# First attention's probabilities made transposed on TensorE, and a reordered second attention, in a one-layer perceiver kernel

## Chip, cores and metric

One core of a Trainium2 chip runs the program. The metric is the device time of one execution in microseconds (us). Three timed runs of the kernel before have a median of 82.4 us; in the shares below, its profiled execution stands for itself.

## What is computed

One layer on 128 rows of x with 256 features, in float32, with 16 heads of 16 features. First each row picks the one row of a context of 12544 rows that has the highest score. Keys and values for a softmax attention over the 128 picked rows come from there. Then a second attention follows without softmax, with a causal mask and a decay per head and row, and a linear layer whose weight has a low-rank part.

```python
# x = x + xattn(layernorm(x), ctx)
qp = einsum('bld,ed->ble', q, Wq)
idx = argmax(einsum('bld,bmd->blm', qp, kv), axis=-1)
mem = take_along_axis(kv, idx[..., None], axis=1)
mk, mv = split(einsum('bld,ed->ble', mem, Wkv), 2, axis=-1)
logits = einsum('bhld,bmd->bhlm', qh, mk) * scale      # one key and value for all heads
out = einsum('bhlm,bmd->bhld', softmax(logits), mv)    # then @ Wc.T
# x = x + attn(layernorm(x))
scores = einsum('bhqd,bhkd->bhqk', q, k) * causal * gamma ** row
out = einsum('bhqk,bhkd->bhqd', scores, v)             # then @ Wo.T + bo
# x = x + ffn(layernorm(x))
ffn = h @ W.T + b + h @ (up_aux @ (lora_up @ (lora_down @ down_aux))).T
```

## The kernel before

The program is written engine by engine: each of SyncE (SP), GpSimd (POOL), ScalarE (ACT), TensorE (PE) and VectorE (DVE) has its own list of instructions, which it works through in order, and semaphores tie them together. So the order of the text on an engine is its queue, and an instruction that waits holds up all that stands behind it.

The context is streamed in 26 units; PE scores each against the queries (line 480, some units as three products of split halves), VectorE finds maximum and place (681, 670), and GpSimd gathers the best row of each query (312). PE transposes the gathered rows and makes the key `mk_t` (scaled by -1/4, so that a minimum is the largest logit), repeated over all 128 partitions, and the value `mv_one`.

**First attention (lines 525 to 570).** `qp_one` holds the queries twice for each feature half c, each time with every second head of 16 features set to zero. The 128 partitions are four strips g of 32, so a product on one strip with one of the two versions e gives one head: the 16 heads are (g, c, e). The loop of line 528 goes strip by strip, four heads each. Every product has the queries as rows and the 128 memories as columns. VectorE takes the minimum of each row (723), ScalarE the exponential with that minimum as bias, one head at a time, with the row's sum into `den` (402). PE transposes the 16 probability tiles (540), VectorE and ScalarE copy them to `probs_t` (731, 407), and PE multiplies by the value into 32 output columns for each strip (556). The reciprocal is taken of 128x16 sums (734), widened to 256 columns (736, 410), transposed by PE (563), copied (738, 412) and multiplied with the heads (742). The output product (569) has the weight as its other side, and 257 columns, the last for the mean.

**Second attention (572 to 627).** VectorE adds x, makes the variance (639), GpSimd the inverse root (301). PE makes the normalised rows transposed (575), then q for both halves and k for both halves (583). q of half 0 and k of half 0 are finished by VectorE (756, 759), those of half 1 by ScalarE (418, 421). The scores (591) are strip products of 256 columns, masked by VectorE (766). v is made by PE (598) and gets its bias and its split into `v_one` on VectorE (777). The heads (613) are again 32-column products; VectorE multiplies by the decay (782). The output is made twice, as rows (621) and transposed (625), the latter on top of `x1c_bo` turned by a product with the identity (618).

**The end.** The last linear product (632) waits for the two halves of `x2c_t`; VectorE makes y from it (796), and two stores, one from SP's and one from ScalarE's queue, write 64 rows each (271, 428).

PE's clock is kept up with products on a tile of zeros (`keep_warm`, line 435), so many at each place as `WARM` has:

```python
WARM = {"x": 14, "norm_0": 1, "copy": 3, "lora": 5, "gather": 8, "mem": 3, "key": 0, "exp": 2, "divide": 2,
        "norm_1": 14}
```

## Time and profile before

| | us |
|---|---|
| Median of three timed runs | 82.4 (81.77 to 83.6) |
| The profiled execution | 81.92 |
| Its span | 80.2 |
| Mean granted clock of TensorE in it | 0.979 |
| First logit product (531) starts | 53.12 |
| Last product with the reciprocal (742) ends | 62.69 |
| The last store is issued | 77.55 |

Times inside the execution count from the start of its span. The difference between span and execution lies outside what the profiler shows. In the profile PE is matrix products, PEld the loading of their stationary side. A float32 product appears as two records, a transpose as one. Busy PE is not PE at its peak, since the ends of products are modelled.

### The profile page before, as it was taken

The page shows a single profiled execution, that of the slowest core. Times are in us where ns is not written, and L with a number is a line of the kernel's source. Part 1 is how long each engine was busy: PE and PEld are TensorE (multiplying, and loading weights), DVE is VectorE, ACT ScalarE, POOL GpSimd, SP SyncE. Part 2 cuts the span into 40 slices and gives each one's busy share as a digit, 9 for nine tenths or more (in the row PEclk, how much of TensorE's full clock was granted, in tenths as well). Part 3 has the DMA queues.
Part 4 walks back from the last instruction along what each step waited for, and adds up shares of the span by engine and source line. Part 5 has one row for each costly group of instructions (what it writes and reads, how often), then busy time and mean ns, then how long its engine had stood idle before and what let it go on. Part 6 is the DMA issues. An engine that isn't in the chain of part 4 may idle for free.

```text
span 80.2 us, 1223 instructions
## 1 busy us (share of the span) xinstructions
PE 73.6 (92%) x403; PEld 49.2 (61%) x403; DVE 55.8 (70%) x142; ACT 28.7 (36%) x81; POOL 36.5 (46%) x73
## 2 busy tenths in 40 slices
PE   4999999999999999999999999599998979989930
PEld 3666443465567467585857556399885769558810
DVE  0437688788989889998998975429666445593720
ACT  5110022328052255553222993119994004400100
POOL 5820007479989989999950009760000063000200
PEclk9999999999999999999999999999569999999999
DMA  0999999999999999999980001100000000000002
GB/s 9 290 324 351 386 409 417 421 417 403 417 405 411 413 400 417 393 372 321 384 303 34 0 0 22 43 4 8 0 0 0 0 0 0 8 0 0 0 0 65
DMA packets 5255, 15.73 MB, mean 196 GB/s; under 512 B 1099, under 2 KB 1505, under 8 KB 5121
## 3 DMA queue, kind: packets, MB, share of 16 engines
q1 hardware_dynamic: 5120, 15.46, 51.2%
q0 software_dynamic: 48, 0.13, 0.6%
q10 hardware_dynamic: 80, 0.07, 0.3%
q8 instruction: 3, 0.05, 0.3%
q14 instruction: 4, 0.02, 0.1%
HBM read 15.53 MB, written 0.13 MB: 195 GB/s over the span
## 4 chain that ended last, share of the span: by engine, by line
PE 77%; DVE 12%; DMA 4%; issue 3%; POOL 1%; DVEq 0%
PE twin L480 45%; PE twin L435 7%; DMA mem<-in_ctx_rows,best_row 4%; PE twin L531 3%; PE twin L540 3%; DVE at L670 3%; DVE top L681 2%; PE twin L583 2%; PE twin L591 2%; PE twin L556 2%; PE twin L613 2%; PE twin L454 1%; PE twin L632 1%; DVE ctx_sb L766 1%; DVE ctx_sb L731 1%
## 5 line engine op out<-in xcount | busy, mean ns | idle before, releaser
L308 POOL TENSOR_TENSOR ctx_lo<-ctx_sb,ctx_hi 128x1024 fp32r<-128x1024 f32 x11 | 26.0, 2378 | 10.6 <-ACT ctx_hi L356 10.6
L480 PE MATMUL twin<-ctx_sb,qp_t 128*128 128x512 f32 (+1 forms) x60 | 24.7, 553 | 0.1
L681 DVE MAX8 top<-twin 128x8 f32<-128x512 f32 (+1 forms) x26 | 17.1, 659 | 3.5 <-PE twin L480 3.5
L356 ACT ACTIVATE ctx_hi<-ctx_sb 128x1024 fp32r<-128x1024 f32 x11 | 11.7, 1060 | 21.6 <-DMA ctx_sb<-in_ctx_units 20.5
L670 DVE FIND_INDEX8 at<-top,twin 128x8 uint32<-128x512 f32 (+1 forms) x26 | 17.1, 659 | 0.0
L480 PEld LDWEIGHTS twin<-ctx_sb,qp_t 128*128 128x128 f32 x60 | 11.2, 189 | 9.5 <-issue 7.0
L435 PE MATMUL twin<-idle 128*128 128x256 bf16 x69 | 12.4, 318 | 1.1 <-DVE idle L641 1.1
L301 POOL TENSOR_TENSOR rstd<-var_eps,neg_half 128x1 f32<-128x1 f32 x3 | 1.7, 560 | 19.4 <-DVE var_eps L639 19.0
L480 PE MATMUL twin<-ctx_hi,qp_hi 128*128 128x512 f32 x22 | 9.7, 524 | 0.0
L435 PEld LDWEIGHTS twin<-idle 128*128 128x128 bf16 x69 | 7.4, 113 | 3.7 <-DVE idle L641 1.1
L480 PE MATMUL twin<-ctx_hi,qp_lo 128*128 128x512 f32 x22 | 6.9, 394 | 0.0
L480 PE MATMUL twin<-ctx_lo,qp_hi 128*128 128x512 f32 x22 | 6.8, 390 | 0.0
L480 PEld LDWEIGHTS twin<-ctx_hi,qp_hi 128*128 128x128 f32 x22 | 4.1, 189 | 3.8 <-issue 3.6
L402 ACT ACTIVATE ctx_sb<-twin,logit_min 128x128 f32<-128x128 f32 x16 | 5.6, 403 | 1.0 <-DVE logit_min L723 1.0
L480 PEld LDWEIGHTS twin<-ctx_lo,qp_hi 128*128 128x128 f32 x22 | 4.1, 188 | 1.0
L480 PEld LDWEIGHTS twin<-ctx_hi,qp_lo 128*128 128x128 f32 x22 | 4.1, 188 | 1.0
L312 POOL DMA_INDIRECT mem<-in_ctx_rows,best_row x1 | 1.2, 1180 | 7.0 <-DVE best_row L699 7.0
L402 ACT ACTIVATION_READ_ACCUMULATOR ctx_sb<-twin,logit_min 128x1 f32 x16 | 3.9, 243 | 0.0
L540 PE MATMUL twin<-ident,ctx_sb 128*128 128x128 f32 x16 | 3.6, 369 | 0.0
L766 DVE TENSOR_TENSOR ctx_sb<-twin,causal 128x256 f32<-128x256 f32 x8 | 2.8, 413 | 0.9 <-PE twin L591 0.9
L723 DVE TENSOR_REDUCE logit_min<-twin 128x4 f32<-128x512 f32 (+1 forms) x5 | 2.7, 581 | 1.0 <-PE twin L531 0.9
L731 DVE COPY ctx_sb<-twin 128x512 f32<-128x512 f32 (+1 forms) x4 | 2.5, 625 | 1.4 <-PE twin L540 1.4
(129 smaller groups left out, 79.5 us busy)
## 6 DMA issues: line engine op xcount, KB each, us to landing
ctx_sb<-in_ctx_units SPq DMA_DIRECT2D x23, 512.0 KB, 13.5
w_sb<-in_weights SPq DMA_DIRECT2D x1, 1536.0 KB, 12.5
ctx_sb<-in_ctx_last SPq DMA_DIRECT2D x2, 256.0 KB, 15.8
row_bias_sb<-in_row_bias SPq DMA_DIRECT2D x1, 384.0 KB, 10.1
wq_sb<-in_wq SPq DMA_DIRECT2D x1, 256.0 KB, 2.8
ctx_sb<-in_ctx_first SPq DMA_DIRECT2D x1, 256.0 KB, 3.3
x_sb<-in_x SPq DMA_DIRECT2D x1, 128.0 KB, 2.2
da_sb<-in_down_aux SPq DMA_DIRECT2D x1, 100.0 KB
```

Source lines behind the costliest of these rows:

```text
L308: pool.tensor_tensor(ctx_lo[:, i % SLOTS, 0:KC * UNITS[u]], ctx_of(u), ctx_hi[:, i % SLOTS, 0:KC * UNITS[u]].bitcast(F32), ALU.subtract).t ...
L356: act.activation(ctx_hi[:, i % SLOTS, 0:KC * UNITS[u]], ctx_of(u), ACT.Copy).then_inc(ctx_hi_done, 1)
L402: act.activation(probs[:, g, j * L:(j + 1) * L], ps[:, (j - first) * L:(j - first + 1) * L], ACT.Exp, bias=logit_min[:, g, j:j + 1], scale ...
L435: pe.matmul(ps[:, 0:256], idle[:, 0:P], idle[:, :], start=True, stop=True)
L480: last = pe.matmul(bank[u % BANKS][:, 0:UNITS[u]], query[:, k, :], part[:, k * UNITS[u]:(k + 1) * UNITS[u]], start=(m == 0), stop=(m == n ...
L531: last = pe.matmul(ps[:, (j - first) * L:(j - first + 1) * L], qp_one[strip, j // PAR, j % PAR, :], mk_t[strip, :], start=True, stop=True)
L540: last = pe.transpose(probs_t_ps[g][j], probs[:, g, j * L:(j + 1) * L], ident[:, :])
L670: dve.max_index(at8[:, t, :], top8[:, t, :], scores_of(t)).then_inc(segment_read, 1)
L681: dve.max(top8[:, t, :], scores_of(t)).then_inc(top8_done, 1)
L723: dve.tensor_reduce(logit_min[:, g, first:end], ps[:, 0:(end - first) * L].rearrange("p (j m) -> p j m", m=L), AX_X, ALU.min).then_inc(log ...
L731: dve.tensor_copy(probs_t[:, g, 0:width], bank[1 + g][:, 0:width]).then_inc(probs_t_by_dve, 1)
L766: dve.tensor_tensor(scores2[:, g, pair].rearrange("p (e l) -> p e l", e=PAR), scores2_ps[c][g].rearrange("p (e l) -> p e l", e=PAR), causa ...
```

## The change

- **Logits twice.** The products of queries and keys are made as before, but half by half and alternating between the strips of a pair, into banks whose pairs VectorE reduces as one (512 columns each, four times). The minima go into a tile of zeros, PE turns it (`min_to_rows`), and ScalarE or VectorE copies it to `min_t`. The logits are made a second time, transposed (`logits_t`, keys as rows), and a product with a selecting tile `take_min` of 0 and -1 subtracts the minimum from every column (`shift_by_min`). ScalarE then takes four exponentials of 128x512, which are `probs_t` at once. The 16 transposes and their copies are gone.
- **Denominators by PE.** `ones_one`, built like `mv_one`, sums the probabilities over the keys for all 16 features of a head. The reciprocal is taken of these 128x128 tiles from PSUM, twice; widening, transposes and copies of it are gone.
- **Second attention.** q and k alternate by half; q's two halves are finished by VectorE, k's by ScalarE. v's bias comes by a product with one row, ahead of the norm; ScalarE splits v. The two identity products stand between the others, and the two outputs alternate by k.
- **The end.** The last product, y and the stores go by halves of the columns.
- `WARM` loses "exp", "divide" has 4 and "norm_1" 10. GpSimd gets five memsets ahead of the first inverse root, and `take_min` behind the gather. VectorE makes `row_is` where `bq_one` was made.

The diff, cut to its core:

```diff
-WARM = {... "key": 0, "exp": 2, "divide": 2, "norm_1": 14}
+WARM = {... "key": 0, "divide": 4, "norm_1": 10}
...
+        logits_ps = [[bank[b][:, 0:PAR * L] for b in half] for half in ((4, 5, 6, 7), (0, 1, 2, 3))]
+        min_t_ps = [bank[b][:, PAR * L:(PAR + 1) * L] for b in (7, 3)]
+        heads_ps, den_ps = [bank[b][:, 0:L] for b in (4, 0)], [bank[b][:, 0:L] for b in (5, 1)]
...
 SP
-            sp.dma_start(out[0:L // 2, :], y[0:L // 2, :]).then_inc(y_out, 16)
+            sp.dma_start(out[:, 0:P], y[:, 0:P]).then_inc(y_out, 16)
...
 POOL
+            pool.memset(logit_min[:, :, :], 0.0).then_inc(logit_min_zeros, 1)
+            for e in range(PAR):
+                pool.memset(ones_one[:, e, DH * e:DH * (e + 1)], 1.0).then_inc(ones_one_done, 1)
+                pool.memset(ones_one[:, e, DH * (1 - e):DH * (2 - e)], 0.0).then_inc(ones_one_done, 1)
...
+            pool.wait_ge(row_is_done, 1)
+            for e in range(PAR):
+                pool.tensor_scalar(take_min[:, e, :], ones[:, :], row_is[:, e:e + 1], -1.0, ALU.mult, ALU.mult).then_inc(take_min_done, 1)
             pool.memset(v_one[:, :, :], 0.0).then_inc(v_zeros, 1)
...
 ACT
-                    act.activation(probs[:, g, j * L:(j + 1) * L], ps[:, (j - first) * L:(j - first + 1) * L], ACT.Exp,
-                                   bias=logit_min[:, g, j:j + 1], scale=-1.0,
-                                   accum_out=den[:, j // PAR, g, j % PAR].unsqueeze(1)).then_inc(probs_done, 1)
+            act.wait_ge(min_t_in_psum, 1)
+            act.activation(min_t[:, 0, :], min_t_ps[0], ACT.Copy).then_inc(min_t0_done, 1)
+            for c in range(KC):
+                for pair in range(PAR):
+                    act.wait_ge(shifted_in_psum, c * GROUPS + PAR * (pair + 1))
+                    act.activation(probs_t[:, c, pair, :].rearrange("p (g n) -> p g n", g=PAR), of_pair(c, pair),
+                                   ACT.Exp, scale=-1.0).then_inc(probs_t_done, 1)
...
+                act.wait_ge(k_in_psum, c + 1)
+                act.activation(k_t[:, c, :], k_ps[c], ACT.Identity, bias=col_bias_sb[:, 1, c:c + 1]).then_inc((k0_done, k1_done)[c], 1)
...
+            act.wait_ge(v_in_psum, 1)
+                act.activation(heads_of(v_one[:, e, :]), heads_of(v_ps), ACT.Copy).then_inc(v_done, 1)
...
 PE
+            for c in range(KC):
+                if c == 1:
+                    pe.wait_ge(mv_done, PAR)
+                for pair in range(PAR):
                     for e in range(PAR):
+                        for g in range(PAR * pair, PAR * (pair + 1)):
+                            last = pe.matmul(logits_ps[c][g][:, e * L:(e + 1) * L], qp_one[strip_of(g), c, e, :], mk_t[strip_of(g), :],
+                                             start=True, stop=True)
+            def logits_t(c, g):
+                pe.matmul(logits_ps[c][g], mk_t[strip_of(g), :], qp_one[strip_of(g), c, :, :].rearrange("p e l -> p (e l)"),
+                          start=True, stop=False)
+            def min_to_rows(c):
+                pe.wait_ge(logit_min_done, PAR * (c + 1))
+                pe.transpose(min_t_ps[c], logit_min[:, c, :], ident[:, :]).then_inc(min_t_in_psum, 1)
+            def shift_by_min(c, pair):
+                for e in range(PAR):
+                    for g in range(PAR * pair, PAR * (pair + 1)):
+                        last = pe.matmul(logits_ps[c][g][:, e * L:(e + 1) * L], take_min[strip_of(g), e, :],
+                                         min_t[strip_of(g), c, :], start=False, stop=(e == PAR - 1))
+            pe.wait_ge(logit_min_done, 1)
+            for g in range(PAR):
+                logits_t(0, g)
+            min_to_rows(0)
+            logits_t(0, PAR)
+            pe.wait_ge(take_min_done, PAR)
+            pe.wait_ge(min_t0_done, 1)
+            shift_by_min(0, 0)
+            logits_t(0, GROUPS - 1)
+            shift_by_min(0, 1)
+            min_to_rows(1)
+            for g in range(GROUPS - 1):
+                logits_t(1, g)
+            pe.wait_ge(min_t1_done, 1)
+            shift_by_min(1, 0)
+            logits_t(1, GROUPS - 1)
+            shift_by_min(1, 1)
+            for c in range(KC):
+                pe.wait_ge(probs_t_done, (c + 1) * PAR)
+                for ps, left, done in ((den_ps, ones_one, den_in_psum), (heads_ps, mv_one, heads_in_psum)):
+                    for e in range(PAR):
+                        for g in range(GROUPS):
+                            last = pe.matmul(ps[c][strip_of(g), :], left[:, e, :], ...)
+                    last.then_inc(done, 1)
...
+            pe.matmul(v_ps, ones[0:1, :], bv_row[0:1, :], start=True, stop=False)
...
-            for ps, name, done in ((q_ps, "attn_q", q_in_psum), (k_ps, "attn_k", k_in_psum)):
-                for c in range(KC):
+            for c in range(KC):
+                for ps, name, done in ((q_ps, "attn_q", q_in_psum), (k_ps, "attn_k", k_in_psum)):
...
 DVE
+            for c in range(KC):
+                for pair in range(PAR):
+                    dve.wait_ge(logits_in_psum, c * GROUPS + PAR * (pair + 1))
+                    dve.tensor_reduce(logit_min[:, c, :]..., of_pair(c, pair)..., AX_X, ALU.min).then_inc(logit_min_done, 1)
+            dve.wait_ge(min_t_in_psum, KC)
+            dve.tensor_copy(min_t[:, 1, :], min_t_ps[1]).then_inc(min_t1_done, 1)
+            for c in range(KC):
+                dve.wait_ge(den_in_psum, c + 1)
+                dve.reciprocal(rden_t[:, c, :], den_ps[c]).then_inc(rden_t_done, 1)
+                dve.wait_ge(rden_t_done, c + 1)
                 dve.wait_ge(heads_in_psum, c + 1)
                 dve.tensor_tensor(heads_t[:, c, :], heads_ps[c], rden_t[:, c, :], ALU.mult).then_inc(heads_done, 1)
...
+            for o in range(KC):
+                dve.wait_ge(ffn_in_psum, o + 1)
+                dve.scalar_tensor_tensor(y[:, half], ffn_ps[o], rstd[:, 2:3], x2_bf[:, half], ALU.mult, ALU.add).then_inc(y_done, 1)
```

PE's queue from the logits to the heads, before (`ctx_sb` is where probabilities and `take_min` lie; the line numbers are those of each kernel):

```order
L531 MATMUL twin<-mk_t,qp_one 128x128 x16
L435 MATMUL twin<-idle 128x256 x2
L540 MATMUL twin<-ident,ctx_sb 128x128 x4
L435 MATMUL twin<-idle 128x256 x2
L540 MATMUL twin<-ident,ctx_sb 128x128 x4
L435 MATMUL twin<-idle 128x256 x2
L540 MATMUL twin<-ident,ctx_sb 128x128 x4
L435 MATMUL twin<-idle 128x256 x2
L540 MATMUL twin<-ident,ctx_sb 128x128 x4
L556 MATMUL twin<-ctx_sb,mv_one 32x128 x8
L563 MATMUL twin<-ident,rden_wide 128x128 x2
L556 MATMUL twin<-ctx_sb,mv_one 32x128 x8
```

and now:

```order
L535 MATMUL twin<-mk_t,qp_one 128x128 x16
L541 MATMUL twin<-qp_one,mk_t 128x256 x2
L546 MATMUL twin<-ident,logit_min 128x128
L541 MATMUL twin<-qp_one,mk_t 128x256
L551 MATMUL twin<-min_t,ctx_sb 128x128 x4
L541 MATMUL twin<-qp_one,mk_t 128x256
L551 MATMUL twin<-min_t,ctx_sb 128x128 x4
L546 MATMUL twin<-ident,logit_min 128x128
L541 MATMUL twin<-qp_one,mk_t 128x256 x3
L551 MATMUL twin<-min_t,ctx_sb 128x128 x4
L541 MATMUL twin<-qp_one,mk_t 128x256
L551 MATMUL twin<-min_t,ctx_sb 128x128 x4
L580 MATMUL twin<-ctx_sb,ones_one 32x128 x8
L580 MATMUL twin<-ctx_sb,mv_one 32x128 x8
L580 MATMUL twin<-ctx_sb,ones_one 32x128 x8
L580 MATMUL twin<-ctx_sb,mv_one 32x128 x8
```

The products of line 535 are the logits, 541 `logits_t`, 551 `shift_by_min`, 546 the turned minima, 580 denominators (`ones_one`) and heads (`mv_one`). The transposes of line 540 have gone, and the denominators of half 0 stand behind the last shifts of half 1.

VectorE's queue from the minima to the products with the reciprocal, before:

```order
L723 TENSOR_REDUCE logit_min<-twin 128x2 x2
L723 TENSOR_REDUCE logit_min<-twin 128x4 x3
L731 COPY ctx_sb<-twin 128x512 x3
L731 COPY ctx_sb<-twin 128x256
L734 RECIPROCAL rden<-den 128x16
L736 COPY rden_wide<-rden 128x128
L738 COPY rden_t<-twin 128x128
L742 TENSOR_TENSOR heads_t<-twin,rden_t 128x128 x2
```

and now:

```order
L755 TENSOR_REDUCE logit_min<-twin 128x2x2 x4
L759 COPY min_t<-twin 128x128
L763 RECIPROCAL rden_t<-twin 128x128
L766 TENSOR_TENSOR heads_t<-twin,rden_t 128x128
L763 RECIPROCAL rden_t<-twin 128x128
L766 TENSOR_TENSOR heads_t<-twin,rden_t 128x128
```

The four copies of probabilities and the widening have gone; the reciprocal has 128 columns in place of 16 and stands there twice, each ahead of its product.

PE's queue from the second attention's heads to the last product, before:

```order
L613 MATMUL twin<-ctx_sb,v_one 32x128 x16
L618 MATMUL twin<-ident,ctx_sb 128x128 x2
L621 MATMUL twin<-w_c,heads_t 128x257 x2
L625 MATMUL twin<-heads_t,w_c 128x128 x4
L435 MATMUL twin<-idle 128x256 x3
L632 MATMUL twin<-ffn_w,x2c_t 128x256 x2
```

and now (from the last strip of the scores):

```order
L630 MATMUL twin<-ident,ctx_sb 128x128
L613 MATMUL twin<-q_one,k_t 128x256
L642 MATMUL twin<-ctx_sb,v_one 32x128 x8
L630 MATMUL twin<-ident,ctx_sb 128x128
L642 MATMUL twin<-ctx_sb,v_one 32x128 x8
L649 MATMUL twin<-w_c,heads_t 128x257
L653 MATMUL twin<-heads_t,w_c 128x128 x2
L649 MATMUL twin<-w_c,heads_t 128x257
L653 MATMUL twin<-heads_t,w_c 128x128 x2
L432 MATMUL twin<-idle 128x256 x3
L662 MATMUL twin<-ffn_w,x2c_t 128x128 x4
```

The identity products (618, now 630) have moved up between scores and heads; the rows' and the transposed output alternate.

## Rows read from the trace of the kernel before

**Rows 1.** The page: span, granted clock by slice, the chain, POOL's costliest group.

```profile
span 80.2 us, 1223 instructions
...
PEclk9999999999999999999999999999569999999999
...
PE 77%; DVE 12%; DMA 4%; issue 3%; POOL 1%; DVEq 0%
PE twin L480 45%; PE twin L435 7%; DMA mem<-in_ctx_rows,best_row 4%; PE twin L531 3%; PE twin L540 3%; DVE at L670 3%; DVE top L681 2%; PE twin L583 2%; PE twin L591 2%; PE twin L556 2%; PE twin L613 2%; PE twin L454 1%; PE twin L632 1%; DVE ctx_sb L766 1%; DVE ctx_sb L731 1%
...
L308 POOL TENSOR_TENSOR ctx_lo<-ctx_sb,ctx_hi 128x1024 fp32r<-128x1024 f32 x11 | 26.0, 2378 | 10.6 <-ACT ctx_hi L356 10.6
```

**Rows 2.** Busy time of each engine in stretches; PEclk is the granted clock.

```profile
core 0: us, PE busy (x) PEld busy (x) DVE busy (x) ACT busy (x) POOL busy (x), PEclk, DMA share, GB/s
...
55.00:56.00 1.00, 1.00 (x14) 0.87 (x12) 1.00 (x2) 1.00 (x8) 0.00 (x0) 1.00 0.00 0
...
56.50:57.00 0.50, 0.50 (x4) 0.38 (x3) 0.32 (x2) 0.50 (x4) 0.00 (x0) 0.50 0.00 0
...
59.00:59.50 0.50, 0.50 (x5) 0.38 (x4) 0.03 (x1) 0.50 (x5) 0.00 (x0) 0.50 0.00 0
...
60.00:60.50 0.50, 0.37 (x3) 0.14 (x1) 0.50 (x3) 0.09 (x1) 0.00 (x0) 1.00 0.00 0
```

**Rows 3.** Timeline of the first attention: start us, us, engine, line, operation.

```profile
53.12 2.79 PE L531 MATMUL twin<-mk_t,qp_one 32*128 32x128 f32 x32
...
53.83 2.89 DVE L723 TENSOR_REDUCE logit_min<-twin 128x2 f32<-128x256 f32 x5 [0.86 <-PE twin L531]
54.29 0.37 ACT L402 ACTIVATE ctx_sb<-twin,logit_min 128x128 f32<-128x128 f32 x1 [1.00 <-DVE logit_min L723]
...
59.45 0.45 ACT L402 ACTIVATE ctx_sb<-twin,logit_min 128x128 f32<-128x128 f32 x1
...
60.41 0.38 ACT L407 ACTIVATE ctx_sb<-twin 128x256 f32<-128x256 f32 x1 [0.42 <-PE twin L540]
60.46 0.24 DVE L734 RECIPROCAL rden<-den 128x16 f32<-128x16 f32 x1
...
61.20 0.44 PE L563 MATMUL twin<-ident,rden_wide 128*128 128x128 f32 x2
61.56 0.29 DVE L738 COPY rden_t<-twin 128x128 f32<-128x128 f32 x1 [0.60 <-PE twin L563]
...
61.57 0.66 PE L556 MATMUL twin<-ctx_sb,mv_one 128*32 128x128 f32 x16
61.67 0.28 ACT L412 ACTIVATE rden_t<-twin 128x128 f32<-128x128 f32 x1 [0.63 <-PE twin L563]
...
62.40 0.29 DVE L742 TENSOR_TENSOR heads_t<-twin,rden_t 128x128 f32<-128x128 f32 x1 [0.22 <-PE twin L556]
```

**Rows 4.** The minima's tile: ns minimum/median/maximum of one reduction.

```profile
L723 DVE TENSOR_REDUCE logit_min<-twin x5: 425/680/692, 53.8 to 56.0; 128x4 f32<-128x512 f32 x3, 128x2 f32<-128x256 f32 x2
```

**Rows 5.** Timeline at the start: a VectorE operation of one column.

```profile
3.68 0.15 DVE L647 TENSOR_SCALAR var_eps<-moments 128x1 f32<-128x1 f32 x1
```

**Rows 6.** Timeline of the second attention and the end, columns as in rows 3.

```profile
66.28 1.86 PEld L583 LDWEIGHTS twin<-normed_t,w_sb 128*128 128x128 f32 x16
...
67.92 0.35 DVE L759 TENSOR_SCALAR k_t<-twin,col_bias_sb 128x128 f32<-128x128 f32 x1 [0.16 <-PE twin L583]
...
68.42 0.71 PE L591 MATMUL twin<-q_one,k_t 32*128 32x256 f32 x8
...
72.93 0.71 PE L618 MATMUL twin<-ident,ctx_sb 128*128 128x128 f32 x4
...
74.62 0.42 DVE L785 TENSOR_TENSOR ctx_sb<-twin,ctx_sb 128x256 f32<-128x256 f32 x1 [1.29 <-PE twin L621]
...
75.43 0.28 DVE L789 COPY x2c_t<-twin 128x128 f32<-128x128 f32 x1
...
77.04 0.48 DVE L796 SCALAR_TENSOR_TENSOR ctx_sb<-twin,rstd,ctx_sb 128x256 f32<-128x256 f32 x1 [0.93 <-PE twin L632]
```

196 lines of the change are left out of this document (72 added, 124 removed).

## Prediction

> **What bounds the kernel now.** I read the page first, then the granted clock by stretches, then the chain of waits with the timeline from 53 us on. The page [rows 1] has a span of 80.2 us, and PE holds 77% of the chain that ended last. Nearly half the span is the scoring of the long context (PE at L480), which the diff leaves alone, and so does all of the chain up to the gather and the key. The reader should look at the row of clock digits: it reads 9 everywhere but in two slices, 28 and 29, where it reads 5 and 6. [...] Before it fell, PE had been busy all the time, but for 2.8 us of it with L531, products on 32 of the 128 rows [rows 3].
>
> The stage that the change rewrites runs from the first logit product at 53.12 to the end of the second `heads_t` product, 62.40 + 0.29 = 62.69 us [rows 3]: 9.57 us. Its limit is ScalarE: sixteen pairs of an exponential and an accumulator read, the first at 54.29 and the last exponential at 59.45, so one every 0.34 us. The half clock costs little there, as PE's transposes wait for the exponentials anyway. Behind the last exponential come a transpose, a copy (L731), the 32-column products (L556), a reciprocal of 16 values, its widening and transposing, and the products of L742.
>
> **The first attention, step by step.** Up to `mk_t` nothing on the chain changes: `bq_one` goes, `row_is` comes, and VectorE waits for the gather there. The new memsets of POOL stand ahead of work that waited 10.6 us for ScalarE [rows 1]. `take_min`, two operations of POOL while the gather's transfer is under way, delays only v's zeros and the decay powers, which are read in the second part. I cost these at nothing; if the cover were gone they would cost their own length, below 1 us.
>
> The sum, at full clock:
> - Logits to rows: the first reduction started 0.71 us after the first product [rows 3]. Now four products on two alternating strips stand ahead of it, as much time as two on one strip, so 53.85. Four reductions of 512 columns at 0.68 us [rows 4] end at 54.55, 55.25, 55.95 and 56.65.
> - The minima of half 0 go to rows: from 55.30 a transpose, which reached its reader 0.36 us after its start (L563 at 61.20, L738 at 61.56), and a ScalarE copy of 0.28 (L412): 55.95. The shift products start at 56.03 and take 0.72 like the first logits: 56.75.
> - An exponential of 128x512. No row has one. ScalarE's copies take 0.28 at 128x128 (L412) and 0.38 at 128x256 (L407) [rows 3], 0.1 for 128 more columns, so 0.6; four exponentials at the old pace would be 1.4, and no less than the 0.38 of half the width is likely. I take 0.6, as the accumulator reads are gone. First exponential to 57.35.
> - The second waits for PE: a 256-column product on strip 3 (0.43) and two rounds of shifts behind it, so 57.48 to 58.08. Behind these shifts in PE's queue stands the transpose of the other half's minima, at 57.3: VectorE has it copied at 57.98, shifts follow, and the exponentials of half 1 run 58.78 to 59.38 and 59.50 to 60.10.
> - The denominators by PE: eight 32-column products took 0.83 us from their start to their reader (61.57 to 62.40 [rows 3]). The queue puts those of half 0 behind the last shifts, so 59.35 to 60.19; those of half 1 start at 60.20 and are there at 61.04, the head products at 61.44.
> - The reciprocal is now taken after widening, over 128x128, and twice. The trace has it at 128x16: 0.24 us, where an operation of one column took 0.15 (L647) [rows 3, 5]. If the difference is the pace of its elements, that is 6 ns each, and 128 make 0.15 + 0.77, with PSUM as source about 0.95. If it is a start-up cost once, the pace is that of a product (0.29 for 128) and it takes 0.36. If all 0.24 us is pace, it takes 1.94. I take 0.95; both ends stay in the range.
> - So VectorE: reciprocal 60.19 to 61.14, product to 61.46, reciprocal 61.49 to 62.44, product 62.47 to 62.76. That is 0.07 later than 62.69. What ScalarE gives back (5.6 us of exponentials become 2.4) is spent on minima, two rounds through PE, and the two reciprocals in series.
>
> [...]
>
> **The clock.** In the trace of before it fell behind 2.8 us of strip products [rows 2, 3]. The new order has nothing but 32-row and 32-column products and two transposes on PE from 53.1 to 60.9, with gaps, and the eight warming products of 128 rows (`exp`) are gone. So I expect the half clock here again, and this time the chain goes through PE: the rest of the first shifts (+0.2), the 256-column product (+0.43), the two rounds behind it (+0.3), the transpose and its longer way (+0.2), and the three products ahead of the next shifts, which outlast the copy (+0.2). Together +1.3 us if the half clock holds for 3 us as before. It is bounded by 0 (the clock stays) and by about 2.5 (it holds until `xattn`: denominators, heads and L569 twice as long, some 1.2 us more).
>
> **The second part** [rows 6]. (1) The strip products L591 started at 68.42, set by `k_t` on VectorE (67.92 + 0.35). Now k of half 0 is PE's second pair and ScalarE copies it; PE's own q and k products end at 66.28 + 1.86 = 68.14 and L591 starts at 68.27: 0.15 less. (2) v moves to ScalarE, two strided copies of 0.3 to 0.4 each, which I estimate to end about 0.1 us before VectorE's two additions do now, so the last L591 starts 0.1 earlier. The bias product takes the place of four warming products. (3) One of the two identity products of `x1c_bo` now stands between the head products of half 0 and 1: the second `heads2_t` comes no earlier than now. But L618's 0.7 us behind it are gone, while half the x2c products slip in ahead of the last of L621: VectorE adds x2c at 74.43 instead of 74.62, 0.19 less in all. From there x2c, its squares and the copy take 1.09 us as now (74.62 to 75.71). (4) The last product in two halves: VectorE's second half takes 0.29 instead of 0.48 and the first is done under the products: 0.42 less in all when the last store is issued. The stores are 128 rows of half the width instead of 64 full rows, the same bytes; no row has one. I cost them at nothing; against me they could cost 0.3, for me 0.2. I take 0.40 for the whole part, between 0.1 and 0.6.
>
> **Sum.** The profiled execution took 81.92 us, 1.7 around its span; the median of the three timed runs is 82.4. 81.92 + 0.07 + 1.3 - 0.40 = 82.9 us.
>
> **The rivals.**
> - The clock holds, or falls where nothing waits for PE. For it: strips now run two to four at once, denser than L531, which had the same strip four times in a row. Against it: PE waits more. 81.92 + 0.07 - 0.40 = 81.6.
> - The clock holds and the reciprocal is quick (0.36). The denominators of half 1 then decide: 61.04, reciprocal to 61.40, product 61.47 to 61.76, 0.93 less than now. 81.92 - 0.93 - 0.40 = 80.6, more than 2% below 82.4. It decides from a reciprocal under 0.4 us. For it is only that one row of 16 columns cannot separate start-up from pace.
> - The reciprocal takes 1.2 us: so it is if only 0.1 of L734's 0.24 is fixed and 16 elements take the rest, 8.7 ns each. Both stand in series with their products, so 0.5 more with the half clock once: 83.4. [...] At the upper bound of 1.94 it would be 84.9.
> - The half clock lasts through the denominators up to L569: 81.92 + 0.07 + 2.5 - 0.40 = 84.1, slower by over 2%. It decides once it covers both the shifts and the denominators. For it: the whole stretch has few 128-row products, and PE is slower to fill it. Against it: before, the half clock ended within 4 us while PE was busy all the time [rows 2].
> - The halves do not overlap as the change says: PE's queue is in order, and it has the second half's minima behind the first half's shifts and the first denominators behind the last shifts. This is already in the sum.
>
> **How the numbers follow.** Half clock once: 0.32, at 82.9 (own range 82.2 to 83.7). Full clock, reciprocal of 0.95: 0.22, at 81.6. Quick reciprocal: 0.15, at 80.6. Reciprocal of 1.2: 0.10, at 83.4. Half clock long, or a reciprocal near its upper bound: 0.21, at 84.1 and above. A measurement of this kernel can tell about 2% from no change, 80.75 to 84.05 around 82.4. Faster: the quick reciprocal and a little of the full-clock case, 0.18. Slower: the long half clock and a little of the case before it, 0.23. Within: 0.59. The range 80.6 to 84.4 leaves 2 in 10 outside.
>
> **What would show it.** Right: RECIPROCAL rows of 0.9 to 1.0; first exponential near 56.8, with durations near 0.6; half clock somewhere between 56 and 60; the end of the second `heads_t` near 64.1; 14.4 us from the end of that product to the end of the last of VectorE, where 14.8 us lie between them now (62.69 to 77.52). Wrong: reciprocals under 0.4, full clock throughout, or the first denominators read before 60 us.

## The result, and the profile after

| | before | after |
|---|---|---|
| median of 20 executions each, us | 83.02 (81.77 to 86.12) | 81.91 (80.98 to 86.58) |
| ratio after / before, 95% interval | | 0.990 (0.986 to 0.994) |
| span of the profiled execution / its whole time, us | 80.2 / 81.92 | 79.7 / 81.44 |

The ratios here and below count only executions within 1.5% of the fastest of their kernel (12 of the 20 of after, in some runs below only two or three), so that long falls of the clock do not enter them. So the change is worth 1%, below the 2% that count as a difference here, but with an interval clear of 1. The forecast was 82.9, half a microsecond above the 82.4 of before: the time went the other way, though inside the range.

The page of after: its span, the granted clock, the chain, and the reciprocal's group (busy us, mean ns of one, the idle time before it).

```profile
span 79.7 us, 1321 instructions
...
PEclk9999999999999999999999999999999999999999
...
PE 67%; DVE 14%; DMA 11%; issue 2%; SPq 2%; POOL 1%; DVEq 0%
...
L763 DVE RECIPROCAL rden_t<-twin 128x128 f32<-128x128 f32 x2 | 1.9, 952 | 1.9 <-PE twin L580 1.9
```

Two things stand out against [rows 1]. The clock reads 9 in all 40 slices, where before it fell in two. And a reciprocal takes 952 ns. The timeline of the first attention (start us, us, engine, line, operation, in brackets the wait ahead of it):

```profile
53.62 1.27 PE L535 MATMUL twin<-mk_t,qp_one 32*128 32x128 f32 x32
...
54.44 2.48 DVE L755 TENSOR_REDUCE logit_min<-twin 128x4 f32<-128x512 f32 x4 [0.97 <-PE twin L535]
...
56.18 0.28 ACT L400 ACTIVATE min_t<-twin 128x128 f32<-128x128 f32 x1 [2.39 <-PE twin L546]
...
57.36 1.09 ACT L404 ACTIVATE ctx_sb<-twin 128x512 f32<-128x512 f32 x2 [0.90 <-PE twin L551]
...
57.96 0.71 PE L541 MATMUL twin<-qp_one,mk_t 32*128 32x256 f32 x6
...
58.49 0.30 PE L551 MATMUL twin<-min_t,ctx_sb 32*128 32x128 f32 x2
...
59.20 1.09 ACT L404 ACTIVATE ctx_sb<-twin 128x512 f32<-128x512 f32 x2 [0.75 <-PE twin L551]
59.57 0.38 PEld L580 LDWEIGHTS twin<-ctx_sb,ones_one 128*32 128x32 f32 x16
...
60.29 0.96 DVE L763 RECIPROCAL rden_t<-twin 128x128 f32<-128x128 f32 x1 [1.93 <-PE twin L580]
61.28 0.29 DVE L766 TENSOR_TENSOR heads_t<-twin,rden_t 128x128 f32<-128x128 f32 x1
61.49 0.95 DVE L763 RECIPROCAL rden_t<-twin 128x128 f32<-128x128 f32 x1
62.47 0.29 DVE L766 TENSOR_TENSOR heads_t<-twin,rden_t 128x128 f32<-128x128 f32 x1
```

The whole step is in two lines that answer to [rows 3]: the first logit product at 53.62, the end of the second `heads_t` product at 62.47 + 0.29 = 62.76. That is 9.14 us, where before took 9.57. The stage is now two bursts of ScalarE, 1.09 us for two exponentials each, with PE between them and behind them, and the two reciprocals in series at the end.

The second attention and the end, answering to [rows 6]:

```profile
68.33 0.71 PE L613 MATMUL twin<-q_one,k_t 32*128 32x256 f32 x8
...
73.49 0.29 DVE L798 TENSOR_TENSOR heads_t<-twin,decay 128x128 f32<-128x128 f32 x1 [0.65 <-PE twin L642]
...
75.01 0.42 DVE L801 TENSOR_TENSOR ctx_sb<-twin,ctx_sb 128x256 f32<-128x256 f32 x1 [1.23 <-PE twin L649]
...
77.01 0.70 DVE L814 SCALAR_TENSOR_TENSOR ctx_sb<-twin,rstd,ctx_sb 128x128 f32<-128x128 f32 x2 [0.51 <-PE twin L662]
77.39 0.35 SPq L264 DMA_DIRECT2D out<-ctx_sb  x1
77.74 0.37 ACTq L425 DMA_DIRECT2D out<-ctx_sb  x1
```

Counted by marks that both kernels have, in their two profiled executions:

| stretch, us | before | after | difference |
|---|---|---|---|
| span's start to the first logit product | 53.12 | 53.62 | +0.50 |
| first logit product to the end of `heads_t` | 9.57 | 9.14 | -0.43 |
| end of `heads_t` to the issue of the last store | 14.87 | 14.98 | +0.11 |
| that issue to the span's end | 2.64 | 1.98 | -0.66 |

The table goes by hundredths of a microsecond, so a sum can be off by 0.01. The first line lies ahead of all edits but the memsets of GpSimd, `take_min` and `row_is`. Over the 18 profiles of this study it varies from 53.1 to 55.2, and with the kernel before alone from 53.12 to 53.99. The rest makes 1.0 us less, and agrees with the 1.1 between the medians. So stages are compared below by their own lengths, and a span only with this line taken off.

### The profile page after: what moved, and what is told of

The parts are those of the page before. It is cut to its first block, busy times and chain, and to the rows that moved or that the text cites. A ratio compares the mean times of both kernels' runs of the same rounds, so it can differ in the third digit from the quotient of the medians.

```text
span 79.7 us, 1321 instructions
## 1 busy us (share of the span) xinstructions
PE 73.5 (92%) x463; PEld 47.7 (60%) x463; DVE 54.9 (69%) x137; ACT 24.6 (31%) x52; POOL 37.6 (47%) x80
## 4 chain that ended last, share of the span: by engine, by line
PE 67%; DVE 14%; DMA 11%; issue 2%; SPq 2%; POOL 1%; DVEq 0%
PE twin L477 44%; DMA ctx_sb<-in_ctx_units 7%; DMA mem<-in_ctx_rows,best_row 4%; PE twin L541 3%; DVE at L701 3%; DVE top L712 3%; PE twin L613 2%; PE twin L605 2%; DVE rden_t L763 2%; PE twin L551 2%; PE twin L642 1%; PE twin L649 1%; PE twin L620 1%; DVE ctx_sb L670 1%; PE twin L630 1%
## 5 line engine op out<-in xcount | busy, mean ns | idle before, releaser
L432 PE MATMUL twin<-idle 128*128 128x256 bf16 x59 | 9.9, 311 | 1.1 <-DVE idle L672 1.1
L432 PEld LDWEIGHTS twin<-idle 128*128 128x128 bf16 x59 | 6.1, 110 | 3.6 <-issue 1.4
L541 PE MATMUL twin<-qp_one,mk_t 32*128 32x256 f32 x16 | 3.2, 426 | 0.3 <-DVE logit_min L755 0.3
L763 DVE RECIPROCAL rden_t<-twin 128x128 f32<-128x128 f32 x2 | 1.9, 952 | 1.9 <-PE twin L580 1.9
L349 ACT ACTIVATE normed_t<-twin 128x128 f32<-128x128 f32 x2 | 0.6, 278 | 8.5 <-PE twin L597 5.9
L755 DVE TENSOR_REDUCE logit_min<-twin 128x4 f32<-128x512 f32 x4 | 2.5, 682 | 1.0 <-PE twin L535 1.0
L701 DVE MATCH_VALUE_LOAD at<-top,twin 128x8 f32 x26 | 2.4, 92 | 0.9
```

Of the source, the lines that this page charges most:

```text
L432: pe.matmul(ps[:, 0:256], idle[:, 0:P], idle[:, :], start=True, stop=True)
L541: pe.matmul(logits_ps[c][g], mk_t[strip_of(g), :], qp_one[strip_of(g), c, :, :].rearrange("p e l -> p (e l)"), start=True, stop=False)
L701: dve.max_index(at8[:, t, :], top8[:, t, :], scores_of(t)).then_inc(segment_read, 1)
L755: dve.tensor_reduce(logit_min[:, c, :].rearrange("p (g r) -> p g r", g=GROUPS)[:, PAR * pair:PAR * (pair + 1), 0:PAR], of_pair(c, pair).re ...
L763: dve.reciprocal(rden_t[:, c, :], den_ps[c]).then_inc(rden_t_done, 1)
```

## The experiments

Stage lengths are those of the table. Medians stand beside the median of before in the same job. "Mean clock" is the mean granted clock of TensorE over one execution, 1.0 where it never fell. Unless said otherwise the edit is to the changed kernel.

**Each half of the change alone.** One kernel has the new first attention with the old second part, the other the reverse; the diffs are the corresponding halves of the change's own.

> The first attention as changed, the second attention and the end as before. Theory A (the traces of before and after): the first attention ends 0.4 us earlier and the rest is unchanged, so 0.4 to 0.5 us below the kernel before, ratio 0.994 to 0.996, with RECIPROCAL at 0.95 us twice and full clock in the profile. Theory B (the sum on record at full clock): +0.07, ratio 1.00. Theory C (the half clock returns in this stage): mean granted clock 0.96 or so and 1.3 us or more above before.

> The second attention and the end as changed, the first attention as before. Theory A: in the trace of after this part is 0.1 us longer than before (62.77 to 77.71 against 62.69 to 77.52 plus), so no gain, ratio 0.998 to 1.002. Theory B (the sum on record): 0.40 us less, ratio 0.995; the second heads2_t at the same distance from x1c as before and x2c 0.19 us earlier.

The first half: stage 9.14, then 14.87 and 2.65 as before; 82.17 against 82.78, ratio 0.993 (0.987 to 0.998). The second half: stage 9.68 with a half-clock stretch as in before, then 14.98 and 1.98; 82.58, ratio 0.996 (0.989 to 1.003). The parts add up (0.993 times 0.996 is 0.989), and each stage is within 0.11 us of its length in the kernel that it came from. So the 0.43 us belongs to the first attention, and the 0.66 to the end of the second part.

**The identity products late.** Back behind the head products:

```diff
-            pe.wait_ge(scores2_done, GROUPS)
-            x1c_bo_to_rows(0)
...
-                if c == 0:
-                    x1c_bo_to_rows(1)
+            for c in range(KC):
+                x1c_bo_to_rows(c)
```

> The changed kernel with the two identity products of x1c_bo behind all head products, as before. Theory A (each turn of PE from strip products to full ones and back costs 0.2 to 0.3 us of waiting, and the two early products make four more turns): the last product with the decay ends 0.4 us earlier than in after, x2c 0.3 to 0.4 earlier, total 0.3 to 0.4 below after. Theory B (the product costs its own length wherever it stands): x2c within 0.1 of after.

The second `heads2_t` came 0.59 us earlier (it starts 10.14 behind the end of `heads_t`, for 10.73), but x2c gained only 0.08, and so did the stage: 14.90 instead of 14.98. Timeline of this kernel:

```profile
72.73 0.29 DVE L796 TENSOR_TENSOR heads_t<-twin,decay 128x128 f32<-128x128 f32 x1 [0.39 <-PE twin L640]
...
73.17 0.60 PE L647 MATMUL twin<-w_c,heads_t 128*128 128x257 f32 x2
73.61 0.61 PE L651 MATMUL twin<-heads_t,w_c 128*128 128x128 f32 x4
74.06 0.60 PE L647 MATMUL twin<-w_c,heads_t 128*128 128x257 f32 x2
74.76 0.42 DVE L799 TENSOR_TENSOR ctx_sb<-twin,ctx_sb 128x256 f32<-128x256 f32 x1 [1.74 <-PE twin L647]
```

The wait of the addition for L647 is 1.74, where it was 1.29 before [rows 6]. What stands in it is L651, the transposed x2c product of half 0, between the row products of the two halves. Median 84.08, ratio 0.988 (0.980 to 0.995); three of its six executions had a mean clock of 0.92 to 0.96, so the ratio rests on two.

**Row products first, then the copies on ScalarE.** The first edit leaves the identity products late and puts all row products ahead of the transposed ones. The second adds both copies of `x2c_t` on ScalarE and turns the last product's loops:

```diff
-                for c in range(KC):
+            for c in range(KC):
+                for k in range(KC):
...
-            act.wait_ge(x2c_t_in_psum, KC)
-            act.activation(x2c_t[:, 1, :], x2c_t_ps[1], ACT.Copy).then_inc(x2c_t1_done, 1)
+            for c in range(KC):
+                act.wait_ge(x2c_t_in_psum, c + 1)
+                act.activation(x2c_t[:, c, :], x2c_t_ps[c], ACT.Copy).then_inc((x2c_t0_done, x2c_t1_done)[c], 1)
...
-            for o in range(KC):
-                for k in range(KC):
+            for k in range(KC):
+                for o in range(KC):
```

> The kernel of e3 with the four row products of the second output ahead of all four transposed ones, as in the kernel before. Theory A (in after and e3 the two transposed products of k=0 stand ahead of the last row product and delay x2c by their 0.45 us, which is where the second part lost its gain): from the second heads2_t to x2c 1.29 us as in before instead of 1.74, the linear layer starts 0.4 to 0.5 us earlier than in e3, total 0.9 to 1.1 below the kernel before plus the 0.4 of the first attention, ratio 0.981 to 0.985. Theory B (the transposed products then end later and the copy waits for them instead): x2c earlier but the last product starts within 0.1 us of e3.

> The kernel of e5 with both copies of x2c_t on ScalarE and the last product by input half first. Theory A (the last product waits for VectorE's copy, which stands behind the squares): it starts 0.2 to 0.3 us earlier than in e5, and the last store goes out 0.1 to 0.35 earlier. Theory B (y waits for the inverse root from GpSimd anyway): the last store within 0.05 of e5.

Rows first: the addition comes 1.29 behind `heads2_t` instead of 1.74, and `heads_t` to the last store's issue is 14.62, of which some 0.16 is the half clock of this profile (below). Without that, 0.44 less than with the identity products late alone. With the copies on ScalarE it is 14.28, 0.70 less than after. Timeline of the latter:

```profile
73.94 0.29 DVE L799 TENSOR_TENSOR heads_t<-twin,decay 128x128 f32<-128x128 f32 x1 [0.39 <-PE twin L641]
74.38 1.03 PE L648 MATMUL twin<-w_c,heads_t 128*128 128x257 f32 x4
75.52 0.42 DVE L802 TENSOR_TENSOR ctx_sb<-twin,ctx_sb 128x256 f32<-128x256 f32 x1 [1.29 <-PE twin L648]
```

Medians 81.84 and 83.42 against 83.94, ratios 0.993 (0.982 to 1.003) and 0.985 (0.973 to 0.996); the latter rests on two executions of six.

The profile of the first shows something else. Its first attention took 11.59 us, though the edit does not touch it, because the clock fell inside it. Stretches of it (columns as in [rows 2]):

```profile
57.00:58.00 1.00, 1.00 (x17) 0.79 (x17) 0.80 (x2) 0.28 (x1) 0.00 (x0) 1.00 0.00 0
...
59.00:60.00 1.00, 1.00 (x10) 0.83 (x12) 0.29 (x1) 0.32 (x1) 0.00 (x0) 0.50 0.00 0
...
64.00:65.00 1.00, 1.00 (x28) 0.92 (x24) 0.54 (x3) 0.00 (x0) 0.00 (x0) 0.50 0.05 16
...
66.00:67.00 1.00, 1.00 (x7) 0.61 (x5) 0.08 (x1) 0.00 (x0) 0.00 (x0) 1.00 0.00 0
```

Half clock from 58.69 to 65.52, 6.8 us, and it costs 2.45 us in the stage and 0.16 in the output product. The shifts and the denominators, both on the path now, lie in it. Here is the forecast's half clock, twice as long as forecast. It starts 4.2 us behind the first logit product.

**The old kernel's strips in turn.** To the kernel before: L531 goes over the four strips in turn instead of one strip after another.

```diff
-            for g, first, end, ps in logit_runs:
...
+            for j in range(HG):
+                for g in range(GROUPS):
...
```

> The kernel before with only the order of its 16 logit products changed: the four strips in turn instead of four products on one strip. Theory A (strip products close together keep the clock up): the 16 products take 1.1 to 1.3 us instead of 2.8 and PE then stands idle until the first exponential; the half clock is gone, mean granted clock 1.0. Theory B (what follows the strips decides, or the moment at which they fall): half clock for some 3 us as before, mean 0.98 or below. Either way the first exponential starts 0.3 to 0.6 us later, and so does the end, unless the clock changes more.

```profile
54.35 1.17 PE L532 MATMUL twin<-mk_t,qp_one 32*128 32x128 f32 x32
...
55.52 0.37 ACT L402 ACTIVATE ctx_sb<-twin,logit_min 128x128 f32<-128x128 f32 x1 [1.00 <-DVE logit_min L725]
...
60.68 0.45 ACT L402 ACTIVATE ctx_sb<-twin,logit_min 128x128 f32<-128x128 f32 x1
...
63.37 0.29 DVE L744 TENSOR_TENSOR heads_t<-twin,rden_t 128x128 f32<-128x128 f32 x1 [0.25 <-PE twin L558]
```

The 16 products take 1.17 us instead of 2.79, but the first exponential starts 1.17 behind the first product and the last one 6.33 behind it, both as in [rows 3]. Stage 9.31, all of it at full clock in the profile; 82.89 against 82.78, ratio 1.005 (1.000 to 1.010). Dense strips alone gain nothing in the median. One of four executions had a mean clock of 0.979, so they do not always keep the clock up either.

**The old kernel with stores by column halves.** Both issued together as before, only the shape is new:

```diff
-            sp.dma_start(out[0:L // 2, :], y[0:L // 2, :]).then_inc(y_out, 16)
+            sp.dma_start(out[:, 0:P], y[:, 0:P]).then_inc(y_out, 16)
...
-            act.dma_start(out[L // 2:L, :], y[L // 2:L, :]).then_inc(y_out, 16)
+            act.dma_start(out[:, P:D], y[:, P:D]).then_inc(y_out, 16)
```

> The kernel before with its two stores by halves of the columns, both still issued when all of y is done. Theory A (the gain at the end, 2.64 us from the last store's issue to the end of the span against 1.98, comes from the shape, 128 pieces of 512 bytes instead of 64 of 1 KB): 2.0 us here too. Theory B (it comes from the two stores being issued one after the other instead of at the same moment): 2.6 us here, and an issue of 0.5 us in both rows.

The last issue to the span's end took 2.21 instead of 2.64; the issues themselves, in the timeline:

```profile
77.68 0.35 SPq L271 DMA_DIRECT2D out<-ctx_sb  x1
77.69 0.38 ACTq L428 DMA_DIRECT2D out<-ctx_sb  x1
```

In the kernel before they took 0.53 and 0.55. So 0.43 of the 0.66 us comes from the shape. The other 0.23 is what is left, and is put down to the first store leaving ahead of the second; no run staggers two stores of the old shape. The lengths repeat: 2.64 to 2.66 in the four profiles with the old shape, 1.98 or 1.99 in twelve of the thirteen with the new end. The thirteenth, strip by strip at half clock, has 3.19, and why isn't known. 82.93 against 83.94, ratio 0.994 (0.982 to 1.007).

**No warming products under the gather.**

```diff
-WARM = {..., "gather": 8, ...}
+WARM = {..., "gather": 0, ...}
```

> The changed kernel without the eight warming products under the gather, so that PE idles some 2 us longer just ahead of the first attention. If the half clock then falls into the first attention, this shows its price there: 1.3 us for one stretch of 3.4 us by the sum on record (9.14 becomes 10.4), 2.5 or more if it lasts to the output product; the executions of the changed kernel with a mean granted clock of 0.956 took 2.9 us more than those at 1.0. If the clock holds, 9.14 again.

Half clock from 54.0 to 67.7, the stage takes 13.80 us (+4.66), the execution 87.22. The new first attention needs the clock: at half clock nearly all the way it is half as long again. The clock fell 0.6 us ahead of the first logit product here, earlier than in any other profile, and it is one execution. In all 18 profiles PE is busy for no more than 0.22 us of the microsecond that starts 3 us ahead of that product; here it is busy for 0.01 us of the one before as well, where the others have 0.90 or more.

**Reciprocals replaced by copies, and strips one after another, first attempt.** The first computes `rden_t` as a copy of the denominators, so its heads aren't divided. The second changes the order of the logits, shown here, and of the shifts in the same way.

```diff
-                dve.reciprocal(rden_t[:, c, :], den_ps[c]).then_inc(rden_t_done, 1)
+                dve.tensor_copy(rden_t[:, c, :], den_ps[c]).then_inc(rden_t_done, 1)
```

```diff
-                    for e in range(PAR):
-                        for g in range(PAR * pair, PAR * (pair + 1)):
+                    for g in range(PAR * pair, PAR * (pair + 1)):
+                        for e in range(PAR):
```

> The changed kernel with both reciprocals replaced by plain copies of the denominators (the probabilities are not normalised; all else is computed). Theory A (two reciprocals of 0.95 us in series with their products decide the first attention's last 2.5 us): at full clock the stage takes 0.9 to 1.1 us less than 9.14, as the denominators and heads of half 1 then come last. Theory B (the head products or the waits on PE decide, the reciprocals are mostly hidden): less than 0.4 us less.

> The changed kernel with the products inside each pair ordered by strip (both of one strip, then both of the other) for the logits and the shifts. Theory A (the sum on record was 0.4 us too long up to the first denominators because products on different strips overlap more than it allowed): the strips overlap less here and the first attention takes 0.2 to 0.5 us more than 9.14. Theory B (the queue runs ahead over four products whatever their order): 9.1 to 9.2.

Both were inconclusive: the clock was at half from 59.5 to 66.3 in the one and from 59.8 to 66.6 in the other, and the stages took 11.15 and 11.28. Neither size can be read under that.

**The best order again, and with warming products inside the stage.** The first is the kernel with the copies on ScalarE, run again. The second adds to it:

```diff
-WARM = {..., "divide": 4, ...}
+WARM = {..., "divide": 8, ...}
...
+                    if c == 1 and pair == 1:
+                        keep_warm(3, bank[3][:, BANK // 2:])
```

> The kernel of e6 once more, since its executions at full clock were few. By the stages of the traces it should be 0.43 (first attention) + 0.6 (from there to the last store) + 0.66 (last store to the end) = 1.7 us below the kernel before at full clock, ratio 0.978 to 0.984, and 0.7 below the changed one. Theory B (what lies ahead of the first attention moves the other way): ratio 0.988 to 0.992 as the changed kernel.

> The kernel of e6 with three warming products of 128 rows among the logits and eight instead of four ahead of the output product. Theory A (full-width products in the first attention keep the clock from falling there): of six executions none or one with a mean granted clock below 0.97, median 0.3 to 1.5 us below that of e11; at full clock the same stages within 0.1 us. Theory B (they do not touch what decides): falls as often as in e11, and 0.0 to 0.3 us longer at full clock.

> The kernel of e12 once more. If its gain is the rarer fall of the clock and the 1.4 to 1.7 us of stages, it is again 1 to 1.5 us below the median of the kernel before, with at most one execution in four below a mean granted clock of 0.98, and 9.14 us for the first attention at full clock. If e12 was luck of the draw: within 0.5 us of the kernel before.

The first again has 9.14 and 14.29, but 82.25 against 82.84, ratio 0.998 (0.993 to 1.003): a miss, the 0.7 us of its second part doesn't show in the median. Some of it goes outside the span: an execution is 1.7 to 2.9 us longer than its span here, 2.1 in the mean, and 1.7 in all of before in this job. And at full clock the spans average 79.8 for 80.7, 0.9 less, where the stages make 1.7; the rest must lie ahead of the first logit product, or in executions unlike the profiled one. With the warming products 81.30 against 82.84, ratio 0.987 (0.981 to 0.993), and in another job 81.32 against 83.19, ratio 0.987 (0.976 to 0.998). The clock by execution differs: without the products 7 of 18 executions had a mean clock below 0.97 (83.8 to 86.7 us), with them 1 of 17 (86.6 us), and one of 0.979. In the one job that has both it is 4 of 12 against 0 of 11, which chance alone could do. They do not exclude a fall: the profile of the first of the two runs has one of 3.4 us, from 0.2 us behind the first logit product on, its stage 10.67; that of the second has none, 9.15.

Nor is the clock all of the gain. Of the executions with a mean clock of 0.995 or more in that job the medians are 81.17 with the products and 81.92 without, though at full clock the stages are the same (9.15 and 14.29, for 9.14 and 14.29). Where these 0.75 us come from is open.

**Both questions again, on the kernel with the warming products.**

> The kernel of e12 with both reciprocals replaced by copies (probabilities not normalised, all else computed). In e9 the half clock covered the answer. Theory A: at full clock the first attention takes 0.9 to 1.1 us less than 9.14. Theory B: less than 0.4 us less.

> The kernel of e12 with logits and shifts ordered strip by strip inside each pair. In e10 the half clock covered the answer. Theory A: at full clock the first attention takes 0.2 to 0.5 us more than 9.14. Theory B (the queue runs ahead over several products whatever their order): 9.1 to 9.2.

Both ran at full clock. Copies for reciprocals, in the timeline:

```profile
60.85 0.29 DVE L766 COPY rden_t<-twin 128x128 f32<-128x128 f32 x1 [1.93 <-PE twin L583]
...
61.72 0.29 DVE L766 COPY rden_t<-twin 128x128 f32<-128x128 f32 x1
...
62.02 1.05 PE L433 MATMUL twin<-idle 128*128 128x256 bf16 x8
62.23 0.29 DVE L769 TENSOR_TENSOR heads_t<-twin,rden_t 128x128 f32<-128x128 f32 x1 [0.21 <-PE twin L583]
...
63.98 0.42 DVE L771 TENSOR_TENSOR ctx_sb<-twin,x0c 128x256 f32<-128x256 f32 x1 [1.46 <-PE twin L592]
```

The stage takes 8.34, 0.80 less, just under the 0.9 expected. So the reciprocals cost 0.80 of their 2 x 0.66 us above a copy: the rest lies under PE, whose products the last `heads_t` now waits for. Little of the 0.80 would reach the end of this kernel as it stands: the eight warming products (L433) hold PE until after 63, and the addition of x comes 9.81 us behind the first logit product, for 9.94 with the reciprocals. Strip by strip takes 9.20 against 9.15, no difference. The order inside a pair of strips is free here.

**The kernel before once more**, unchanged.

> The kernel before, unchanged, for a profile in which the clock stays up in the first attention. Theory A (its half clock of 3.4 us costs almost nothing, since ScalarE decides): 9.5 to 9.6 us for the first attention. Theory B (part of the 0.43 us between the two kernels is the half clock of the profile of before): 9.3 or less.

Its clock fell earlier than in the profile of [rows 2 and 3], from 54.2 to 64.5:

```profile
53.99 4.88 PE L531 MATMUL twin<-mk_t,qp_one 32*128 32x128 f32 x32
```

L531 takes 4.88 us for 2.79, the stage 12.39, the execution 85.64. The old kernel pays for a long stretch too: 2.8 us more than 9.57 for 10.2 us at half clock, where the new one pays 2.6 for 6.8 and 4.7 for 13.7. What its short fall costs, which this run was to show, it leaves open.

## Why the prediction missed

By its own steps, with the forecast's numbers against those of after.

1. **The likeliest case, the half clock (+1.3), is the step that failed.** It was argued from the strip products and the missing warming products. In the profile of after the clock never fell, and 16 of its 20 executions have a mean clock of 0.995 or more (80.98 to 82.55 us). Only four took longer, three at 0.96 (84.4 to 84.9) and one at 0.92 (86.6). The half clock under the new stage exists, and its prices were near (forecast 1.3 for 3 us, 2.5 at most): 3.4 us of half clock cost the new stage 1.5 in the profile with the warming products (10.67 for 9.15). But it comes in about one execution in five, and there it holds longer: 6.8 us of it cost 2.6 in the profile of rows first, and the three executions at 0.96 took 2.5 to 3.0 more than the median. So the forecast missed how often, and for how long.

   The reason it gave is not borne out either. The fall in the trace of before was no exception there: in four later jobs 32 of 52 executions of before have a mean clock below 0.985, 19 of them below 0.97, and the share of the latter goes from 2 in 11 to 8 in 11 by job. But strip products alone did not carry it over. The new order ran them at full clock in most executions, and where the clock did fall, it did so anywhere from 0.6 us ahead of the first logit product to 4.7 behind it (nine of the 18 profiles), twice within 0.3 us behind it, when hardly a strip product had run. What does bring it down stays open.
2. **The price of before's own fall was small, but not nothing.** Its page had one, and I took it to cost little. The executions do not settle it: in one job four of before with a mean clock of 0.974 to 0.978 took 81.77 to 82.24 us, and eight at 1.0 took 81.78 to 83.23; in another five at 0.974 to 0.979 took 82.08 to 83.33, and two at 1.0 took 81.70 and 82.57. The stages say more. With the strips in turn, at full clock, the exponentials start and end where they do in before, and the stage is 0.26 shorter behind them. So the 3.4 us under ScalarE's exponentials cost nothing while those run and about 0.26 in the transposes behind them. Of the 0.43 us of the table some 0.26 is then before's half clock, and 0.17 the new order at full clock on both sides. Long falls are dear: the 19 executions below 0.97 took 83.3 to 86.3.
3. **The full-clock sum: +0.07 forecast, -0.43 measured.** Counted from the first logit product, forecast against measured: first reduction 0.73 and 0.82; minima copied from 2.55 and 2.56; first exponential 3.63 and 3.74; exponentials of half 0 done 4.96 and 4.83, of half 1 6.98 and 6.67; denominators of half 0 at their reader 7.07 and 6.67. The last one is the mis-sized term: 0.40 us. The forecast laid PE's logits, shifts and denominators end to end in queue order. In the timeline products on different strips overlap (L541 runs from 57.96 to 58.67, and L551 starts inside it at 58.49), so the denominators start 5.95 behind the first product, for 6.23, and take 0.72 from their start at 59.57 to their reader, not 0.83. How much the strips matter shows in the logits of the old kernel: 16 products take 2.79 us with four in a row on one strip, 1.17 with the strips in turn. No run takes the overlap away in the new order, so that it makes up the 0.28 is read from the timeline. The other 0.1 is that the second reciprocal starts 0.08 before the product ahead of it ends. The loads of weights overlap products too: in the trace of after that of one L541 starts at 58.61, 0.22 us ahead of its product, while L551 runs on other strips (58.51 to 59.01).

```profile
58.51 0.50 PE L551 MATMUL twin<-min_t,ctx_sb 32*128 32x128 f32 x6
58.61 0.18 PEld L541 LDWEIGHTS twin<-qp_one,mk_t 32*128 32x128 f32 x1
...
58.83 0.37 PE L541 MATMUL twin<-qp_one,mk_t 32*128 32x256 f32 x1
```

   Two in a row on one strip cost nothing more than the two strips of a pair in turn (9.20 and 9.15 for the stage); four in a row do, for the products alone (2.79 for 1.17).
4. **The exponential and the reciprocal were right.** 0.594 us against 0.6 taken; 0.952 against 0.95. Of the three readings of L734's 0.24 us the middle one holds, about 6 ns an element. The cases with 0.36 and with 1.2 are out.
5. **The second part: -0.40 forecast to the last issue, +0.11 measured.** Its step (1) held: L613 starts 5.57 behind the end of `heads_t`, for 5.73 before, 0.16 earlier (forecast 0.15). (2) was 0.04, not 0.1: v was ready 0.43 earlier, but the first identity product (L630) now stands ahead of the last scores in PE's queue. (3) failed: the second `heads2_t` was forecast at about its old place ("no earlier than now") and came 0.38 later. The two identity products stand in front of head products, and moving them back gave 0.33 at the first `heads2_t` and 0.59 at the second. x2c was forecast 0.19 earlier and came 0.32 later. Taking the identity product away left the addition waiting 1.74; taking the transposed products out of its way brought that to 1.29. Of the 0.51 that x2c missed its forecast by, 0.38 is thus the later `heads2_t`, and 0.13 the way from there to x2c, 1.52 for 1.39. The forecast had seen that transposed products would slip in, and counted a net gain all the same. (4) held: the end by halves gives 0.20, forecast 0.23 (the 0.42 in all less the 0.19 of (3)).
6. **The stores: forecast 0, bounds +0.3 and -0.2, measured -0.66.** Outside the bounds. Their shape gives 0.43, and what is left, put down to their staggering, 0.23.

So the sum at full clock was 81.92 + 0.07 - 0.40 = 81.6, and by the stages it is 81.92 - 0.43 + 0.11 - 0.66 = 80.9, plus what varies ahead of the first logit product. That the full-clock sum lands near the 81.44 of the profiled execution is luck: the second part lost 0.51 against the forecast, the stores gave 0.66 and the first attention 0.50 more than forecast, and the stretch ahead of the first logit product happened to be 0.50 longer. Of the signs that the forecast named, the reciprocals (0.95) and the exponentials (0.594, the first 3.74 behind the first logit product, for 3.63) came out; the full clock throughout, one of its signs of being wrong, did too. The forecast lay above the result by the half clock, which it took as the likeliest case with a chance of 0.32.

**The kernel that came of it.** With the identity products late, rows first, both copies on ScalarE and the warming products, the medians are 81.30 and 81.32 where before has 82.84 and 83.19. Its stages at full clock sum to 0.7 us less than after's. No run put it beside after in one job, and the same stages without the warming products did not show their 0.7 us in the executions, so that difference rests on the stages of single profiles.

**What stays open.** No profile caught the kernel before with its own first attention wholly at full clock, so the 0.26 us above rests on the strips in turn, whose order changed no exponential's place. Why the clock falls in one execution and not in the next of the same kernel isn't settled either: the two profiles of the kernel with the warming products have it at half from 0.2 us behind the first logit product, and not at all.

## What to carry to other kernels

A clock fall seen in one trace of one kernel says little on the next kernel: ask for the mean clock of many executions before it goes into the sum, and price it by which products would lie under it, as the kernel before pays about 0.3 us for 3.4 us of half clock and 2.8 for 10.2. Do not lay queued products on different strips end to end (16 of them took 2.79 us with four in a row on one strip, 1.17 with the strips in turn); and a product moved ahead of the one that the next engine waits for delays it (two of them by 0.59 us here), however useful it is later. Look at the last stores as at any stage: their shape alone gave 0.43 us here, as much as the rewritten attention.

## What the runs showed of the hardware

- The same 64 KB leave in 0.35 us of issue as 128 rows of 512 bytes and in 0.53 as 64 rows of 1024, and the span ends 0.43 us earlier behind them.
- The half clock lasted from 3.4 to 13.7 us where it fell in or just ahead of the first attention, and cost the new stage 1.5 us in the first case and 4.7 in the last.
- Sixteen products on 32 rows take 2.79 us with four in a row on one strip, 1.17 with the four strips in turn, 1.27 in pairs of strips, all at full clock.
- With full-width warming products inside a stage of strip products the share of executions with a mean clock below 0.97 went from 7 in 18 to 1 in 17, over different jobs.
- VectorE's reciprocal takes 0.24 us on 16 columns and 0.95 on 128, with the source in PSUM in the second; a copy of those 128 takes 0.29.
